# Long convolution with a router: three half-length sums on even and odd chunks in place of two triangles

## The edit

The eight chunks of a channel are ordered even then odd. With F the even, G the odd half of the Toeplitz blocks, three sums over half as many distances are formed: `middle` (F's tiles on the sum of even and odd inputs, in `pairs`), `evens` and `odds` (tiles of steps, differences of the filter, on the odd input with its sign turned and on the even input). ScalarE copies the middle sum to the second half of the same PSUM tile, and `evens` and `odds` add to one half each. All three have 12 matmuls of 512, 384, 256 and 128 columns, so a channel still has 36 matmuls; none has more than four distances. Each channel loads a tile of F (0.5 MB in pieces of 128 elements, two transfers) beside its 1 MB tile of steps. GpSimd adds the pairs, ScalarE and VectorE split them into high and low; the split of u goes in halves and by channel. The last product of the router's weights goes from VectorE to ScalarE. The filter row in memory has 34 pieces of 64, in place of 16. The hand-written last group is gone: the common group runs to the end.

```diff
+ORDER = tuple(range(0, NC, 2)) + tuple(range(1, NC, 2))
+NK = 2 * NA + 2
-ROW = P + L
+ROW = P + NK * NI
...
+            def load_evens(g, k, j):
+                if not (isinstance(g, int) and g == 0):
+                    sp.wait_ge(middle_done, 2 * g + j - 1)
+                sp.wait_ge(filter_written, 16 * g + 16)
...
+                for part in range(2):
+                    sp.dma_start(toe_f[j][:, part, first:HALF, :].bitcast(F32),
+                                 toeplitz(k, j, range(part, part + 1), 2 * P * first, [[2 * P, HALF - first], [1, P]]))\
+                      .then_inc(f_loaded[j], 16)
+            def load_steps(g, k, j):
+                slot = (2 * k + j) % 4
...
+                sp.dma_start(toe_g[slot][:, :, :, :].rearrange("p t c i -> p t (c i)").bitcast(F32),
+                             toeplitz(k, j, range(2), P + L, [[1, L]])).then_inc(g_loaded[slot], 16)
...
+            def add_pairs(g, it, k, j):
+                pool.wait_ge(u_loaded[k % 2], loads(it, k))
...
+                nc.gpsimd.tensor_tensor(pairs[j][:, :, :], us[k % 2][:, 0:HALF, j, :],
+                                        us[k % 2][:, HALF:NC, j, :], ALU.add).then_inc(s_ready[j], 1)
...
+            def copy_middle(g, j):
+                act.wait_ge(middle_done, 2 * g + j + 1)
...
+                nc.scalar.activation(y[j][:, HALF:NC, :], y[j][:, 0:HALF, :], ACT.Copy).then_inc(copied, 1)
+            def scale_weights(g):
...
+                for j in range(2):
+                    ins = nc.scalar.activation(weight2[:, j, :, :], kept[:, j, :].unsqueeze(1).broadcast_to([P, 2, E]),
+                                               ACT.Copy, scale=rsum[:, j:j + 1])
...
-            def split(g, k):
-                dve.wait_ge(u_hi_ready, g + 1)
-                nc.vector.tensor_tensor(u_lo[k % 2][:, :, :, :], us[k % 2][:, :, :, :],
-                                        u_hi[k % 2][:, :, :, :].bitcast(F32), ALU.subtract)\
-                  .then_inc(u_lo_ready, 1)
+            def split(g, k, j):
+                dve.wait_ge(u_hi_ready[j], g + 1)
+                lo, hi = u_lo[k % 2][:, :, j, :], u_hi[k % 2][:, :, j, :].bitcast(F32)
+                nc.vector.tensor_tensor(lo[:, 0:HALF, :], us[k % 2][:, 0:HALF, j, :], hi[:, 0:HALF, :], ALU.subtract)
+                nc.vector.scalar_tensor_tensor(lo[:, HALF:NC, :], us[k % 2][:, HALF:NC, j, :], -1.0, hi[:, HALF:NC, :],
+                                               ALU.mult, ALU.subtract).then_inc(u_lo_ready[j], 1)
+            def split_pairs(g, j):
+                dve.wait_ge(s_hi_ready[j], g + 1)
+                nc.vector.tensor_tensor(s_lo[j][:, :, :], pairs[j][:, :, :], s_hi[j][:, :, :].bitcast(F32),
+                                        ALU.subtract).then_inc(s_lo_ready[j], 1)
...
-                parts = ((0, u_hi[k % 2]), (0, u_lo[k % 2]), (1, u_hi[k % 2]))
-                work = [(0, 0)] + [(d, p) for d in range(1, first + HALF) for p in range(3)] + [(0, 1), (0, 2)]
-                    lo, hi = max(first, d), first + HALF
-                    ins = nc.tensor.matmul(y[j][:, lo:hi, :], toe[slot][:, part, d * P:(d + 1) * P],
-                                           u[:, lo - d:hi - d, j, :], start=(n == 0), stop=(n == len(work) - 1))
+            def terms(first, into, tiles, hi, lo):
+                work = [(d, p) for d in range(HALF) for p in range(3)]
+                for n, (d, p) in enumerate(work):
+                    part, moving = ((0, hi), (0, lo), (1, hi))[p]
+                    ins = nc.tensor.matmul(into[:, d:HALF, :], tiles(part, d), moving[:, 0:HALF - d, :],
+                                           start=first and n == 0, stop=n == len(work) - 1,
+                                           skip_group_check=not first)
...
             def group(g, it, k):
-                convolve(g, it, k, 0, 0)
+                    middle(g, 0)
...
                     weight_sums(g - 2)
                     bias(g - 2, 0)
-                convolve(g, it, k, 0, 1)
                     tokens(g - 1)
+                    evens(g, it, k, 0)
+                    odds(g, k, 0)
+                    middle(g, 1)
                     bias(g - 2, 1)
-                convolve(g, it, k, 1, 0)
+                    evens(g, it, k, 1)
                     filters_of(g + 2, it, k + 2)
-                convolve(g, it, k, 1, 1)
+                    odds(g, k, 1)
                     weights(g - 1)
...
+            run(pe, group, G + 2)
```

More of the change, by code:

```diff
@@ L145, in build @@
         wsum_p = bank_s[:, 0:256]
[L146 to L150, removed]
+        filter_p = bank_s[0:NK, 256:384]
         x_loaded = [sem(f"x_loaded{i}") for i in range(2)]
         u_loaded = [sem(f"u_loaded{i}") for i in range(2)]
-        first_loaded = [sem(f"first_loaded{i}") for i in range(2)]
-        toe_loaded = [sem(f"toe_loaded{i}") for i in range(4)]
+        first_loaded = sem("first_loaded")
+        f_loaded = [sem(f"f_loaded{i}") for i in range(2)]
+        g_loaded = [sem(f"g_loaded{i}") for i in range(4)]
         out_stored = [sem(f"out_stored{i}") for i in range(4)]
         modes_loaded = sem("modes_loaded")
+        skip_loaded = sem("skip_loaded")
+        skip_step = sem("skip_step")
         steps_loaded = sem("steps_loaded")
@@ L182, in build @@
         k_lo_ready = sem("k_lo_ready")
-        u_hi_ready = sem("u_hi_ready")
-        u_lo_ready = sem("u_lo_ready")
-        conv_half = sem("conv_half")
+        s_ready = [sem(f"s_ready{i}") for i in range(2)]
+        s_hi_ready = [sem(f"s_hi_ready{i}") for i in range(2)]
+        s_lo_ready = [sem(f"s_lo_ready{i}") for i in range(2)]
+        u_hi_ready = [sem(f"u_hi_ready{i}") for i in range(2)]
+        u_lo_ready = [sem(f"u_lo_ready{i}") for i in range(2)]
+        middle_done = sem("middle_done")
+        copied = sem("copied")
+        even_done = sem("even_done")
+        odd_done = sem("odd_done")
+        idle_done = sem("idle_done")
         z_half = sem("z_half")
@@ L242, in _, with write_filter @@
             sp.dma_start(filters[:, 0:P], zeros[:, :]).then_inc(pad_written, 16)
-            def write_filter(g):
+            def write_filter(g, k):
                 sp.wait_ge(k_lo_ready, g + 1)
-                sp.dma_start(filters[bass.ts(g, 4), P:ROW].rearrange("r (a i) -> a r i", a=NA),
+                rows = slice(4 * (k % UNROLL), 4 * (k % UNROLL) + 4)
+                sp.dma_start(filters[rows, P:ROW].rearrange("r (a i) -> a r i", a=NK),
                              k_parts[:, :, :, :].bitcast(F32).rearrange("a s t i -> a (s t) i")).then_inc(filter_written, 16)
[L249 to L257, removed]
@@ L259, in _ @@
-            sp.wait_ge(pad_written, 16)
[L260 to L266, removed]
+            def load_evens(g, k, j):
+                if not (isinstance(g, int) and g == 0):
+                    sp.wait_ge(middle_done, 2 * g + j - 1)
+                sp.wait_ge(filter_written, 16 * g + 16)
+                first = 0
+                if isinstance(g, int) and g == 0 and j == 0:
+                    sp.dma_start(toe_f[j][:, :, 0, :].bitcast(F32), toeplitz(k, j, range(2), 0, [[1, P]]))\
+                      .then_inc(first_loaded, 16)
+                    first = 1
+                for part in range(2):
+                    sp.dma_start(toe_f[j][:, part, first:HALF, :].bitcast(F32),
+                                 toeplitz(k, j, range(part, part + 1), 2 * P * first, [[2 * P, HALF - first], [1, P]]))\
+                      .then_inc(f_loaded[j], 16)
@@ new lines, in load_steps, with load_u @@
+            def load_steps(g, k, j):
+                slot = (2 * k + j) % 4
+                if not (isinstance(g, int) and g < 2):
+                    sp.wait_ge(odd_done, 2 * g + j - 3)
+                sp.wait_ge(filter_written, 16 * g + 16)
+                sp.dma_start(toe_g[slot][:, :, :, :].rearrange("p t c i -> p t (c i)").bitcast(F32),
+                             toeplitz(k, j, range(2), P + L, [[1, L]])).then_inc(g_loaded[slot], 16)
+            def load_u(g, k):
+                sp.wait_ge(u_lo_ready[1], g - 1)
+                sp.wait_ge(s_lo_ready[1], g - 1)
+                sp.dma_start(us[k % 2][:, :, :, :], x_rev[g]).then_inc(u_loaded[k % 2], 16)
@@ new lines, in load_x, with store @@
+            def load_x(g, k):
+                if not (isinstance(g, int) and g < 2):
+                    sp.wait_ge(final, 2 * g - 2)
+                sp.dma_start(xs[k % 2][:, :, :, :], x[g]).then_inc(x_loaded[k % 2], 16)
+            def store(g, k):
+                sp.wait_ge(final, 2 * g + 2)
+                sp.dma_start(out[g], zs[k % 4][:, :, :, :].rearrange("p c j b -> p (c j b)"))\
+                  .then_inc(out_stored[k % 4], 16)
+            sp.wait_ge(pad_written, 16)
+            write_filter(0, 0)
@@ L268, in group @@
+            load_evens(0, 0, 0)
+            load_steps(0, 0, 0)
+            load_evens(0, 0, 1)
+            load_steps(0, 0, 1)
+            write_filter(1, 1)
```

(151 more changed lines are left out.)

370 lines of the change are left out of this document (118 added, 252 removed).

## The program it belongs to

```python
K = 2.0 * einsum('hn,hnl->hl', Ct, exp(dtA * l)).real            # H=64, N=64, L=1024
y = irfft(rfft(u, 2L) * rfft(K, 2L))[..., :L] + u * D[:, None]   # causal convolution, B=128
z = y * (arange(L) < length[:, None])[:, None, :]
logits = z.reshape(B * H, L) @ router_weight.T + router_bias     # E=64
top_w, top_i = top_k(softmax(logits), 8)
w = scatter(top_w, top_i)                                        # [B * H, E]
x + z * sum(top_w) + w @ expert_bias
```

## The kernel as it stood

| | |
|---|---|
| time, median of 3 | 624.56 us (624.45 to 624.6) |
| profiled execution: its time, its span | 624.58 us, 622.8 us |
| TensorE matmul busy | 593.9 us (95%) |
| VectorE busy | 526.0 us (84%) |
| GpSimd busy | 204.8 us (33%) |
| ScalarE busy | 156.0 us (25%) |
| moved by DMA | 169.80 MB, mean 273 GB/s, share 72.3% |
| chain that ended last | PE 91%, DVE 6% |

### Its profile

The page is one execution under the profiler, slowest core; times in us unless marked ns, Lnnn a source line. Parts: engine busy times, 40 slices in busy tenths (PEclk is TensorE's granted clock), DMA queues, the critical chain, the costliest instruction groups (busy, mean ns, idle before and its releaser), DMA issues.

```text
span 622.8 us, 10520 instructions
## 1 busy us (share of the span) xinstructions
PE 593.9 (95%) x3675; PEld 492.3 (79%) x3675; DVE 526.0 (84%) x932; ACT 156.0 (25%) x304; POOL 204.8 (33%) x114
## 2 busy tenths in 40 slices
PE   0699999999999999999999999999999999999996
PEld 0478888888888888888888888888888888888884
DVE  7895987899798988889878997989878998777875
ACT  4123322142202422213221431124222132222010
POOL 2250335313632135333253136421253332222334
PEclk9999999999999999999999999999999999999998
DMA  6477757787977777787777788767678877775943
GB/s 216 148 259 270 271 174 253 299 315 318 334 288 263 268 266 298 312 337 276 265 266 267 299 317 335 270 265 267 265 301 325 327 269 267 269 275 233 376 148 136
DMA packets 35940, 169.80 MB, mean 273 GB/s; under 512 B 5842, under 2 KB 6866, under 8 KB 23762
## 3 DMA queue, kind: packets, MB, share of 16 engines
q1 hardware_dynamic: 35922, 169.56, 72.3%
HBM read 135.40 MB, written 34.14 MB: 272 GB/s over the span
## 4 chain that ended last, share of the span: by engine, by line
PE 91%; DVE 6%; POOL 1%; issue 0%; DMA 0%; ACT 0%; DVEq 0%
PE y L956 66%; PE bank_t L970 9%; PE bias_p L1013 5%; PE bias_p L1015 5%; PE bank_s L921 2%; PE bank_s L1000 2%; PE bank_t L979 1%; PE bank_t L989 1%; DVE cx L516 1%; POOL ph_lo L318 1%; DVE ph L533 1%; DVE ph_int L531 1%; DVE mask L823 0%; DVE cx L510 0%; POOL ph L321 0%
## 5 line engine op out<-in xcount | busy, mean ns | idle before, releaser
L956 PE MATMUL y<-u_hi,toe 128*128 128x512 f32 (+3 forms) x1536 | 413.2, 345 | 0.9 <-DMA toe<-filters 0.9
L956 PEld LDWEIGHTS y<-u_hi,toe 128*128 128x128 f32 x1536 | 270.0, 189 | 27.2 <-DMA toe<-filters 1.3
L332 POOL TENSOR_TENSOR zs<-zs,xs 128x1024 f32<-128x1024 f32 x62 | 149.4, 2410 | 382.1 <-DVE zs L757 371.8
L956 PE MATMUL y<-u_lo,toe 128*128 128x512 f32 (+3 forms) x768 | 264.8, 353 | 0.0
L956 PEld LDWEIGHTS y<-u_lo,toe 128*128 128x128 f32 x768 | 144.8, 189 | 16.2
L699 DVE TENSOR_TENSOR zs<-y,mask 128x512 f32<-128x512 f32 x128 | 87.8, 687 | 71.8 <-PE y L956 71.8
L689 DVE TENSOR_TENSOR u_lo<-us,u_hi 128x2048 fp32r<-128x2048 f32 x32 | 76.4, 2387 | 0.0
L757 DVE TENSOR_TENSOR zs<-zs,bias_p 128x1024 f32<-128x1024 f32 x62 | 75.4, 1216 | 1.1
L748 DVE TENSOR_TENSOR zs<-zs,bank_s 128x1024 f32<-128x1024 f32 x62 | 74.9, 1209 | 0.5 <-PE bank_s L1000 0.5
L734 DVE TENSOR_TENSOR weight<-kept,rsum 128x256 f32<-128x256 f32 x31 | 73.6, 2375 | 1.1
L462 ACT ACTIVATE escore<-token,neg_max 128x64 f32<-128x64 f32 x62 | 21.2, 343 | 196.9 <-DVE neg_max L717 196.9
(11 more groups left out here) (131 smaller groups left out, 391.4 us busy)
## 6 DMA issues: line engine op xcount, KB each, us to landing
toe<-filters SPq DMA_DIRECT2D x63, 1024.0 KB, 7.3
us<-in_x_rev SPq DMA_DIRECT2D x32, 1024.0 KB, 13.7
xs<-in_x SPq DMA_DIRECT2D x32, 1024.0 KB, 11.9
out_dram<-zs SPq DMA_DIRECT2D x31, 1024.0 KB, 10.3
out_dram<-zs SPq DMA_DIRECT2D x2, 512.0 KB, 2.7
ebt<-in_expert_bias SPq DMA_DIRECT2D x1, 512.0 KB, 5.2
filters<-k_parts SPq DMA_DIRECT2D x32, 16.0 KB, 1.5
toe<-filters SPq DMA_DIRECT2D x1, 512.0 KB, 5.2
```

The lines of the kernel that those rows point to most:

```text
L332: nc.gpsimd.tensor_tensor(zs[k % 4][:, cs, :, :], zs[k % 4][:, cs, :, :], xs[k % 2][:, cs, :, :], ALU.add).then_inc(final, 1)
L956: ins = nc.tensor.matmul(y[j][:, lo:hi, :], toe[slot][:, part, d * P:(d + 1) * P], u[:, lo - d:hi - d, j, :], start=(n == 0), stop=(n == l ...
```

## Expected

TensorE was taken to bound the kernel. A group loses 0.9 us, over 31 groups 28 us, and the end adds 8 us: 624.6 - 28 + 8, about 604 us, with a range of 582 to 648 us.

## On the chip

Slower: a run takes 11.9% more time than it did.

The kernel got slower: 699.1 us (697.92 to 700.4) for 624.58 us, a ratio of 1.1194 (95% interval 1.1168 to 1.122). The profiled execution took 700.11 us, its span is 698.3 us. Some kernels here have executions in a slower state, and these are left out of the ratios, so a ratio need not be that of the medians.

The account below looks back on a forecast made before the run.

Parts of the forecast that it names:

- TensorE's saving: In a middle group: three short sums a channel, 6.06 us for 6.82 us, so a group loses about 1.4 us.
- the queue taken as a rate: DMA queue: 6 MB a group need 16.6 to 19.9 us; TensorE waits now and then, a group takes about 17.3 us.
- The bytes: Transfers of a group, 6 MB for 5 MB: the added MB costs between 2.8 and 6.1 us.
- its two sums: The queue's need a group: 16.6 us at the group's own rate, 19.9 us at the first 512-byte pieces' rate.
- The 512-byte pieces: The added MB in runs of 512 bytes: at 173 GB/s per busy time it costs 6.1 us a group.
- The way to a slower kernel: The 512-byte reads stay slow, the queue sets a group of 19 us, the time is about 655 us; slower 0.38.
- VectorE and GpSimd, counted as even: In a group: VectorE loses a 2.375 us product, gains two splits that may stall behind GpSimd's two added additions; net zero.
- The end: After the common groups: the hand-written end goes and the end becomes serial, 8 us more, three of GpSimd's 2.41 us.

## Afterwards

### Why the prediction was wrong

The forecast was 604 us with a range of 582 to 648, faster at 0.58. Measured was 699.1 us.

**TensorE's saving: right.** It was read that a channel's 36 matmuls would go from 6.82 to 6.06 us; they take 5.79 us at full clock.

**The step that failed: the queue taken as a rate.** The forecast put the queue's need at between 16.6 and 19.9 us a group and let TensorE "wait now and then", 17.3 us a group. It took the transfers to overlap everything and had no term for a round trip. But the filter rows (34 KB a group) are written to memory and read back as the tiles, by one queue, and the write is issued behind the 6 MB of the group. Before, a group needed 13.8 us of 18.21, and SyncE stood waiting for the rows to be made (397.6 us over the run), so the queue was empty when the write came, and the loads followed it after 1.65 us. After, the rows are ready while the queue is full: the write lands 10.4 us after its issue, when all ahead of it has drained, and only then does the next load of F's tiles (`toe_f`) go out, for which TensorE waits in turn (28.5 us over the run). A group is the drain, the write and the restart one after the other, 20.15 us in the stretch read, with the engines at a share of 0.86.

**The main cause, shown.** It is the wait for that write to land. With the tiles read from the filter rows of the group before, so that no load waits for the write, and the same bytes in the same order, the kernel took 637.64 us: 61 of the 74.5 us lost are that wait. The convolutions then end at 606.0 us (671.0 after, 608.5 before); what is left of the loss lies in the end. The 61 us include what TensorE's clock had lost by the waits: its granted mean in the middle of the run was 1.00 before, 0.95 after, and 1.00 again without the wait. The place of the write counts most: split into 32 and 2 pieces in the old place it left 700.22 us; moved to ScalarE's queue it brought the ratio to the kernel before from 1.1194 to 1.0541 (a median of 663.75 us); split there, to 1.0379 (649.34 us). Why it still waits there was not settled, and another place in SyncE's own order was not tried.

**The bytes: a second bound, nearer the middle of what was summed.** Without the wait the DMA engines have a share of 1.00, and the 32 groups from the first to the last convolution take 18.0 us each ((606.0 - 29.9) / 32), hardly less than before ((608.5 - 25.9) / 32 = 18.2). That the bytes hold it there is shown too: with GpSimd's addition of x cut short as well the kernel took 627.21 us, and with x also loaded to an eighth, about as many bytes less as the change had added, 603.13 us: 17.1 us a group ((577.9 - 29.7) / 32), with TensorE busy for 98% of the middle. With all of x it was 17.8 us a group ((600.4 - 29.6) / 32), so bytes as many as the sixth MB take back 0.7 of the 1.1 us that TensorE gains. The forecast's mean of 17.3 us sized this too low; the middle of its two sums was 18.25.

**The 512-byte pieces: wrong suspect.** The way to a slower kernel was put on their rate of 173 GB/s per busy time, read just after the first loads began. With the tiles of F read in runs of 2 KB the kernel took 698.37 us. The number fits a queue that starts up on filter rows better than short pieces: with the 2 KB runs the first loads of a group still move 137 to 154 GB/s at shares of 0.66 to 0.78, and in the kernel before, where the runs were of 4 KB, a group began no faster, 98 GB/s at 0.65 (151 GB/s per busy time; the last two columns are the DMA share and GB/s):

```profile
320.00:321.00 1.00, 1.00 (x6) 0.83 (x5) 1.00 (x2) 0.00 (x0) 0.00 (x0) 1.00 0.65 98
```

What short pieces cost without the wait was not tried.

**VectorE and GpSimd, counted as even: nearly so here.** VectorE stands behind GpSimd more than before, but it sets little of the time: with GpSimd's addition of x cut to 8 columns of 256 VectorE's busy time fell by 61 us, the kernel by 5 (693.99 us). It matters more once the wait is gone: there the same cut gave 10 us, about half of it in the end.

**The end: sized too small.** 8 us more were forecast for the end, which had become serial, as three of GpSimd's additions; from the last convolution matmul on it is 13.0 us more (27.3 for 14.3). With the additions cut short, in the run without the wait, the end took 23.2 us for 27.3, so they are 4.1 us of it. The rest was not taken apart; TensorE's granted clock in the end was 0.70, for 0.87 before.

### What to carry to other kernels

Here a queue with 24% of its time free was also a queue that was empty when a small transfer came; the change filled it and made that transfer wait for all that was ahead. Where data goes out to memory and comes back, count the round trip as a chain of its own (ready, write behind the backlog, read), and not as bytes over a rate. A queue of its own for the write gave back a good half of the loss. Two more ways follow from the cause and were not tried in a kernel that computes the right result: to make the data a group earlier (the run that read the rows of the group before shows what that can give, 61 us), or to bound what is queued ahead of the write.

### What the runs showed of the hardware

A transfer of 34 KB on a second queue hardly overtook what was on the first: from its issue to the load that waited for it took 7.0 us in one stretch, and 11.7 us where more was queued on the first, for 10.4 us on the one queue. The Trainium skill, page DMA: Bandwidth & Descriptors, section Queues, rings and completion order, says that an engine takes turns between its queues a packet at a time. The stretch of 7.0 us agrees: the engines were still at a share of 1.09 and 422 GB/s in the last microsecond before that load. The stretch of 11.7 us doesn't show it: there the share had fallen to 0.25 and then 0.00.

The same page, section Why a DMA increments its semaphore by 16 and not by 1, says that a transfer is spread over the largest number of engines up to 16 that divides the slowest dimension of both its sides, which is 2 for 34 pieces and 16 for 32. The runs agree: split, the write on its own queue brought the ratio from 1.0541 to 1.0379. How many engines carried it wasn't measured directly, but the packets of that queue fit (packets, MB, share; 30 writes in one piece, then split):

```profile
q10 hardware_dynamic: 4140, 1.04, 0.7%
```
```profile
q10 hardware_dynamic: 4620, 1.05, 0.8%
```

A write has 34 x 4 = 136 runs; the counts are 138 and 154 a write, 2 and 18 more, as many as the engines by that rule (2, and 16 + 2), if each adds one packet to a transfer.

GpSimd can hold VectorE up until its instruction ends: 1566 ns for 128x2 elements that took 169 before the change. In one group that instruction began at 336.81 us and ended at 338.41, and GpSimd's addition, begun before it, at 338.38. The Trainium skill, page SBUF — State Buffer, section SBUF: two separate sides, tells of a port pair of the two that one holds for a whole instruction, and for VectorE names operations in a two-port mode and those with two SBUF inputs. The trace agrees on the length of the hold. This instruction has one SBUF input, 2 columns of `top8` a row, so it would have to be of the first kind, and no run shows in which mode it ran. That GpSimd is the cause is borne out by its short addition: in the run without the wait the same instruction takes 1586 ns, and with the short addition there 372 ns:

```profile
L816 DVE TENSOR_SCALAR neg_max<-top 128x2 f32<-128x2 f32 x32 | 50.8, 1586 | 1.1
```
```profile
L816 DVE TENSOR_SCALAR neg_max<-top 128x2 f32<-128x2 f32 x32 | 11.9, 372 | 1.1
```

Reads of the overlapping filter rows (128 rows, each shifted by one element) seem slow, in short or long runs. By the order of the queue they are what moves from 332 to 334 us of the changed kernel: 280 and 209 GB/s at shares of 0.95 and 0.98, where 418 GB/s at 0.99 were reached between 328 and 330 us; with runs of 2 KB it was 272 GB/s at 0.98 (332 to 333 us). Which transfer moved when is argued from the order alone, and why they are slow was not tried.
